# Weight casts gathered into two bundles, and reread tiles transposed one product later

### What does this kernel compute?

```python
# x: (8, 2048, 4096); each core computes one of the 8
x = x + _layernorm(attn(_layernorm(x)))     # single head, d = 1024
x = x + _layernorm(ffn(_layernorm(x)))
# attn: qkv = x @ Wqkv + b; softmax(q k^T / 32) v; @ Wo + bo
# ffn: permute columns, 16 groups of 256: gelu(t @ up[g]) @ down[g], permute back
```

### What was edited?

The casts are issued at other places of the GpSimd program. In the projections two casts instead of one are issued in stages 11, 12, 17 and 18 as well (20 in all, before 16). In attention the 16 casts that were issued two at a time at tiles 2 to 9 become 12: five at tile 2 and seven at tile 6. The three `xc` transfers of tiles 0, 1 and 2 move too, two to tile 2 and one to tile 6. Within a tile the casts now stand behind the store of x1 and the small power on GpSimd, where before they stood ahead of them. The four blocks of reread tile 12 are transposed after M7 and M6 of job 19 and M4 and M5 of job 20; before it was after M3, M7 and M6 of job 19 and M4 of job 20.

```diff
@@ def blocks_after(j, m)
     if j == 19:
         if m <= M2:
             out += [(14 + m // 2, m % 2 * 2), (14 + m // 2, m % 2 * 2 + 1)]
-        else:
-            out.append((12, m - M3))
-    if j == 20 and m == M4:
-        out.append((12, 3))
-    elif j == 20 and m <= M3:
+        elif m >= M7:
+            out.append((12, m - M7))
+    if j == 20 and m <= M5:
+        out.append((12, 2 + m))
+    if j == 20 and M5 <= m <= M3:
         out.append((13, m - M5))
@@ GpSimd, projections
                     elif 7 <= s < 19:
-                        for _i in range(2 if 13 <= s < 17 else 1):
+                        for _i in range(2 if 11 <= s else 1):
                             cast_ud(nud)
                             nud += 1
@@ GpSimd, attention
+                UD_AT = {2: 5, 6: 7}
+                XC_AT = {2: (0, 1), 6: (2,)}
...
-                    if t < 3:
-                        g.dma_start(out=xc_hh[t], in_=x_h[(t + 13) * 128:(t + 14) * 128, :]
-                                    ).then_inc(s_xc.h, 16)
-                    for _i in range(2):
-                        if t >= 2 and nud < 32:
-                            cast_ud(nud)
-                            nud += 1
                     if t >= 1:
                         pow_x(t - 1)
                     store_x1(t)
+                    for _i in range(UD_AT.get(t, 0)):
+                        cast_ud(nud)
+                        nud += 1
+                    for i in XC_AT.get(t, ()):
+                        g.dma_start(out=xc_hh[i], in_=x_h[(i + 13) * 128:(i + 14) * 128, :]
+                                    ).then_inc(s_xc.h, 16)
```

### What does the profiler show before the change?

The page is one execution under the profiler, slowest core; times in us unless marked ns, Lnnn a source line. Parts: engine busy times, 40 slices in busy tenths (PEclk is TensorE's granted clock), DMA queues, the critical chain, the costliest instruction groups (busy, mean ns, idle before and its releaser), DMA issues.

```text
span 1611.7 us, 32287 instructions; the slowest of 8 cores (1599.3 to 1611.7 us)
## 1 busy us (share of the span) xinstructions
PE 1536.9 (95%) x12246; PEld 1182.6 (73%) x12288; DVE 857.0 (53%) x1424; ACT 653.1 (41%) x820; POOL 205.6 (13%) x371
## 2 busy tenths in 40 slices
PE   2889999998999999999999999989999999999995
PEld 2778999887888888854444444434688888888884
DVE  6575666674634434331562633727546656655655
ACT  3331322114010111121452443524767777776775
POOL 4100101010101111010010111101001111211110
PEclk8989999999999999999999999999999999999997
DMA  9995798988698885699376994988976668767755
GB/s 140 165 166 88 122 147 156 174 142 147 116 161 117 132 131 92 124 190 171 79 130 114 182 159 82 199 181 253 308 246 173 185 190 173 211 188 197 182 128 212
DMA packets 156070, 260.10 MB, mean 161 GB/s; under 512 B 99760, under 2 KB 107952, under 8 KB 144304
## 3 DMA queue, kind: packets, MB, share of 16 engines
q0 software_dynamic: 42640, 175.13, 58.2%
q1 hardware_dynamic: 113280, 82.90, 20.9%
HBM read 284.21 MB, written 80.74 MB: 226 GB/s over the span
## 4 chain that ended last, share of the span: by engine, by line
PE 84%; DMA 9%; DVE 3%; issue 2%; ACT 1%; POOL 0%; DVEq 0%; POOLq 0%; ACTq 0%; SPq 0%
PE bank L813 31%; PE ps_f L974 14%; PE ps_m L960 14%; PE ps_p L906 9%; PE ps_p L891 7%; PE ps_s L861 6%; DMA xb<-x 4%; DMA x_scr<-u 2%; DMA u<-x 2%; PE ps_g L771 2%; PE ps_t L745 1%; DMA xh<-h_scr 1%; DMA fb<-wk 1%; DVE pb L1434 1%; DVE obl L1588 1%
## 5 line engine op out<-in xcount | busy, mean ns | idle before, releaser
L813 PE MATMUL bank<-A,fb 128*128 128x256 bf16 x2816 | 317.9, 273 | 1.5 <-DVE A L1238 1.5
L813 PEld LDWEIGHTS bank<-A,fb 128*128 128x128 bf16 x2816 | 275.7, 98 | 34.0 <-issue 1.7
L1155 ACT ACTIVATE midT<-ps_m 128x1024 bf16<-128x1024 f32 x256 | 248.0, 1020 | 117.0 <-PE ps_m L960 116.7
L960 PE MATMUL ps_m<-h2T,ud_sb 128*128 128x256 bf16 x2048 | 244.5, 273 | 0.5 <-ACT midT L1155 0.5
L974 PE MATMUL ps_f<-ud_sb,midT 128*128 128x256 bf16 x2048 | 244.3, 273 | 0.0
L813 PE MATMUL bank<-S,fb 128*128 128x256 bf16 x2112 | 242.3, 273 | 1.1 <-ACT sd L1031 1.1
L906 PE MATMUL ps_p<-wo_sb,oT 128*128 128x512 bf16 x1004 | 222.9, 380 | 6.7 <-DVE pb L1434 5.7
L813 PEld LDWEIGHTS bank<-S,fb 128*128 128x128 bf16 x2112 | 205.3, 98 | 24.6 <-issue 1.4
L960 PEld LDWEIGHTS ps_m<-h2T,ud_sb 128*128 128x128 bf16 x2048 | 200.1, 98 | 24.4 <-issue 0.8
L974 PEld LDWEIGHTS ps_f<-ud_sb,midT 128*128 128x128 bf16 x2048 | 200.3, 98 | 23.2
L906 PEld LDWEIGHTS ps_p<-wo_sb,oT 128*128 128x128 bf16 x1024 | 100.2, 98 | 127.4 <-issue 7.3
(11 more groups left out here) (108 smaller groups left out, 1420.2 us busy)
## 6 DMA issues: line engine op xcount, KB each, us to landing
out<-ob POOLq DMA_DIRECT2D x56, 512.0 KB, 4.3
fb<-wk POOLq DMA_DIRECT2D x32, 512.0 KB, 10.7
fb<-wv POOLq DMA_DIRECT2D x32, 512.0 KB, 9.0
x_scr<-u POOLq DMA_DIRECT2D x16, 1024.0 KB, 16.5
xf<-x_scr SPq DMA_DIRECT2D x16, 1024.0 KB, 6.8
ud_sb<-ud_scr SPq DMA_DIRECT2D x16, 1024.0 KB, 20.1
xq<-x_scr POOLq DMA_DIRECT2D x56, 256.0 KB, 5.7
u<-x POOLq DMA_DIRECT2D x13, 1024.0 KB, 13.8
```

The lines of the kernel that those rows point to most:

```text
L813: i = tn.matmul(to, b_form(s, m)[:, ct, :], a_form(un, m)[:, ct, :], start=(fresh and ct == 0), stop=(ct == 15), skip_group_check=not fresh)
L960: i = tn.matmul(ps_m[h][:, mi, :], up_sb[gi][:, kt, mt, :], h2T[:, 2 * gi + kt, :], start=(kt == 0), stop=(kt == 1))
L1155: s.activation(midT[gg % 2][:, 4 * h:4 * h + 4, :], ps_m[h][:], AF.Gelu).then_inc(s_gel.h, 1)
```

### What were the times without the change?

| what | us |
|---|---|
| time, median of 3 runs | 1620.54 (1618.01 to 1620.86) |
| time of the profiled execution | 1613.26 |
| its span, slowest core (the eight: 1599.3 to 1611.7) | 1611.7 |
| TensorE busy | 1536.9 (95%) |
| VectorE busy | 857.0 (53%) |
| ScalarE busy | 653.1 (41%) |

### What happened to the run time?

The edit cost 1.3% of the run time.

The changed kernel took 1641.94 us (median of 4 runs, 1638.73 to 1664.39), the kernel before 1619.66 us beside it: a ratio of 1.0132, 95% interval 1.0112 to 1.0152. It is slower by 22 us, where 6 us less were forecast.

What follows compares the result with a forecast made beforehand. TensorE, busy 95% of the span, was taken as the bound, so only its idle time could be won. Terms 4.5 + 2.5 - 1 = 6 us took 1620.5 to about 1614.5; predicted 1615 us, range 1610 to 1620.

Steps and rivals of the forecast that it cites:

- after the third tile's store no residual tile is due for a long time, so a bundle of 4.5 MB fits: Attention: casts issued around 830 and 940 us fit beside 7 us scores, 28 us probabilities times V, 7 us scores.
- The length of the bundle: Attention: 4.5 MB as written needs 23 us, perhaps 35, at the loaded stretch's 200 GB/s.
- The gain in attention: Projection products waited 5.7 us for eviction of an earlier result; casts leaving the residual tile's chain return 4 to 5 us.
- The later transposes of the reread tile: Projections: a 1.75 us product fills the 4.5 us load wait, and the slow product may recover: 2 to 3 us gained.
- The added casts in the projections: Four casts of 512 KB join stages with transfers 89% of full; the last weight block's delay may add 1 us.
- the sum of 6 us: Whole kernel: 4.5 from attention plus 2.5 from projections minus 1 for added casts, 1620.5 to about 1614.5 us.
- The way to the slower side that the prediction named: Bundles or added casts make weight blocks or residual tiles 5 us late at several places on late-ending cores: 1624 us; slower 0.11.

### Why was the prediction wrong?

**The step that failed: after the third tile's store no residual tile is due for a long time, so a bundle of 4.5 MB fits.** It didn't fit, and the residual tiles were not the only thing to look at. The transpose of the softmax result uses the same DMA engines, and it is released by the end of the product with V, inside the supposed free stretch. With the changed kernel that transpose landed 43.9 us after its issue on a core that ends at 1635.9 us, and the scores of the next tile waited 25.5 us for the softmax behind it. Before, no core had such a wait. With the bundles taken out and all else kept the kernel took 1616.97 us, ratio 0.9997 (0.9986 to 1.0008). So the bundles are the main cause of the 22 us.

**The length of the bundle was under-estimated.** It was put at 23 to 35 us, from the 200 GB/s of a stretch in which stores and loads moved. On that core its packets took 46 us (843 to 889 us): 28 us for 2.5 MB of weight casts and about 20 us for 2 MB of residual casts, some 100 GB/s as written. These casts read float32 and write half as many bytes, both in memory. At 23 or 35 us it would have ended at 866 or 878 us, before the transpose began. As it was, it also outlasted the stretch without a residual tile: the next load was issued at 885 us, with 3.8 us of the bundle to come.

**What turned a delay of 10 us into one of 35 was a third party, the load of the next residual tile.** The overlap of bundle and transpose alone is cheap. With that load, and so the store of x1 behind it, held until the transpose had landed, and the bundles unchanged, the transpose took 9 to 12 us, the longest wait of the scores was 1.3 us, and the kernel took 1615.25 us, ratio 0.9994 (0.9969 to 1.0020). Without that hold the load was issued at 885.0 us into the unfinished transpose, and for 31 us the DMA engines were full and moved 59 GB/s; with it they moved 166 GB/s in the same stretch. The moment counts: in the traces of all kernels with bundles, the transpose that came at the end of a bundle took 3 to 16 us where the load was issued after the end of the bundle or less than 2 us before it, and 25 to 44 us where it was issued 3 us or more before. The size of packets isn't the reason: with the order inside the bundles turned round, so that the transposes met 4 KB packets instead of 32 KB ones, the kernel took 1644.32 us.

The page "DMA: Bandwidth & Descriptors" of the Trainium skill (section "Queues, rings and completion order") says that each DMA engine takes turns between the queues that have work, a packet at a time. That agrees with a transpose of 256 B packets that takes 3 us alone and 9 to 12 us beside the tail of the bundle. Where the 59 GB/s come from is open. In that state one 256 B packet occupied its engine for 0.31 us (median, core 6, 892 to 912 us), with the load held for 0.02 us, and no run shows what makes it longer.

**The gain in attention was real and came in full, on half of the cores.** The step was that the output projection waited 5.7 us for VectorE, and 4 to 5 us of it would come back. With the residual-tile casts put back where they were, and the weight casts still in bundles, no core had any such wait, and from the first product with V to the first FFN product every core took 407.5 us. Before, the four even cores took 412.3 to 415.6 us and the odd ones 407.5 to 408.5. The kernel took 1617.51 us all the same, for the reason below.

**The later transposes of the reread tile gave about what was forecast, less a wait not seen.** Forecast were 2 to 3 us. On the core that had waited 4.5 us for the tile, 0.3 us was left, and the slow product behind it (3.6 us) went back to 1.9. But two transposes after one product made the second wait for ScalarE to empty its buffer, 2.1 us on that core. In waits that is 2.1 us won, and 1.7 us more by the product, some 4 us on that core; the median of the eight cores gained 1.6 us in the same stretch (21.6 to 20.0 us). Before, only four of the eight cores had a slow product there.

**The added casts in the projections cost more than forecast.** Put at 1 us, they cost about 7. With the bundles out, the slowest core waited 5.8 us there against 1.1, behind weight blocks that took 13.5 and 15.1 us to land, and the granted clock of TensorE behind the two waits was 0.93 and 0.97 against 1.00. From the last transpose of the reread tiles to the first product with V the cores took 336.6 us (median) against 329.7, and 330.0 in the kernel with the bundles but without the added casts.

**Even without the stall the sum of 6 us did not show.** The waits for VectorE of 4 to 6 us were on the four even cores only, the odd ones had 0.8 us at most and ended 8 us earlier, at 1600 us. The added casts delayed every core. With the residual load held, the slowest span is 1611.9 us against 1611.7 before, and all cores end between 1604.8 and 1611.9. What the even cores won by one part they lost by the other, and the odd ones only lost. The way to the slower side that the prediction named, at 0.11 and 1624 us, had weight blocks or residual tiles late by 5 us; the weight blocks were, but the transposes, which cost most, were not in it.

### What carries over to other kernels?

Before you move transfers into a stretch that looks free, list everything that uses the DMA engines there, on every queue, with the instant at which each is released; a transpose that a softmax waits for counts more than bulk loads. Take the length of a bundle from the same kind of transfer: memory-to-memory casts ran at some 100 GB/s as written here, half of the 200 GB/s that mixed traffic showed. Where a short, urgent transfer falls into the tail of a long one, hold back the next bulk transfer until the urgent one has landed: here one such wait took the whole loss of 1.3% away.

### What did the hardware show that was not expected?

A DMA transpose of a 128 x 2048 tile took 3 us of packets alone (865 to 868 us), 9 to 12 us beside the tail of a bundle with the next load held back, and 35 to 44 us (878 to 913 and 880 to 924) where a 1 MB load, and then a 1 MB store, had joined both. In that state all of them are slow, 28 to 44 us each to landing, and the engines are full at 59 GB/s: one 256 B packet of the transpose took 0.31 us instead of 0.02. The state did not come each time these kinds met. Before the change a transpose beside a cast and a store (901 to 905 us on core 6) took 4 us, and with the load held until the first transpose had landed, the next transpose ran beside that load and its store in 7 to 8 us on all eight cores. With bundles it came where the load was issued 3 us or more before the end of the bundle, but in the kernel with the bundles alone three cores also had it without one, at the last transpose (1075 to 1112 us on core 2). The load rather than the store seems to set it off, as the hold moved the load by 6 us and the store by less than 1; neither was tried alone. It also comes by a few microseconds of timing: in one execution of the changed kernel core 2 had no such wait and ended at 1603.4 us, and core 7 waited 50.1 us in two pieces and ended at 1662.8.
